# Mixing the first group's two middle chunks in halves of the targets, at score tiles 18 to 25

### Which function is being tuned?

```python
msg = h_neigh[None, :, :] + E[edge_types]
q = (h_target @ Wq.T + bq).reshape(Bt, H, DH)            # 512 x 8 x 16
k = (msg @ Wk.T + bk).reshape(Bt, Bn, H, DH)
v = (msg @ Wv.T + bv).reshape(Bt, Bn, H, DH)
scores = jnp.einsum('bhd,bnhd->bhn', q, k) / np.sqrt(DH).astype(np.float32)
mask = adjacency[:, None, :] == 0
scores = jnp.where(mask, jnp.float32(-1000000000.0), scores)
attn = jax.nn.softmax(scores, axis=-1)
attn = jnp.where(mask, jnp.float32(0.0), attn)
out = jnp.einsum('bhn,bnhd->bhd', attn, v).reshape(Bt, d)
return out @ Wo.T + bo
...
x = _layernorm(x + _L0_gnn_ref(x, L0_gnn_h_neigh, adj, adj, ...), axis=-1)
```

### Which lines change?

The four chunks of the first group were mixed whole, after shifted tiles 19, 23, 25 and 27. Now chunk 0 follows tile 18, chunk 1 follows tiles 20 and 21 in two halves of 256 targets, chunk 2 follows tiles 22 and 23 in halves, and chunk 3 follows tile 25. The halves write the same PSUM bank as before. The copy of the mixed bank after exponential 28 and all other engines' programs stay.

```diff
 LEAD = 8
-MIX_AFTER = (19, 23, 25, 27)
+
+MIX_AFTER = {18: (0,), 20: (1, 0), 21: (1, 1), 22: (2, 0), 23: (2, 1), 25: (3,)}
 COPY_AFTER = 28
...
-            def mix(g, c):
+            def mix(g, c, half=None):
...
                 for piece in range(pieces):
                     cols = slice(piece * T // pieces, (piece + 1) * T // pieces)
+                    ps = mixed_ps[g][piece]
+                    if half is not None:
+                        cols = slice(half * T // 2, (half + 1) * T // 2)
+                        ps = ps[:, cols]
                     for j in range(GROUP):
                         h = GROUP * g + j
-                        last = nc.tensor.matmul(mixed_ps[g][piece][j * LANE:(j + 1) * LANE, :], values[:, c, h, :],
-                                                probs[:, h, c, cols], start=first, stop=end)
+                        last = nc.tensor.matmul(ps[j * LANE:(j + 1) * LANE, :], values[:, c, h, :],
+                                                probs[:, h, c, cols], start=first, stop=end,
+                                                skip_group_check=half is not None)
...
                 col_tile(s)
-                for c, after in enumerate(MIX_AFTER):
-                    if s == after:
-                        mix(0, c)
+                if s in MIX_AFTER:
+                    mix(0, *MIX_AFTER[s])
```

### Where does the old version spend its time?

The page is one execution under the profiler, slowest core; times in us unless marked ns, Lnnn a source line. Parts: engine busy times, 40 slices in busy tenths (PEclk is TensorE's granted clock), DMA queues, the critical chain, the costliest instruction groups (busy, mean ns, idle before and its releaser), DMA issues.

```text
span 57.5 us, 876 instructions
## 1 busy us (share of the span) xinstructions
PE 46.9 (81%) x268; PEld 20.0 (35%) x268; DVE 39.8 (69%) x111; ACT 32.9 (57%) x60; POOL 31.1 (54%) x32
## 2 busy tenths in 40 slices
PE   1999879998719499999988999989999699989000
PEld 0342155441103145635223232332213467468000
DVE  2003896869328999956897893897999994166640
ACT  4300264965406745198598989858498990523600
POOL 2998392291001898967818888894957950000000
PEclk9999999999999999999999999999999999999999
DMA  0789999977999500000000000000000000000033
GB/s 0 184 335 237 339 325 404 338 198 234 261 214 194 111 0 0 0 6 0 0 0 0 11 0 0 0 0 0 6 0 0 0 0 11 0 0 0 0 89 93
DMA packets 4038, 5.17 MB, mean 90 GB/s; under 512 B 401, under 2 KB 2578, under 8 KB 4034
## 3 DMA queue, kind: packets, MB, share of 16 engines
q1 hardware_dynamic: 3762, 4.40, 27.2%
q0 software_dynamic: 272, 0.72, 4.6%
HBM read 3.28 MB, written 0.26 MB: 62 GB/s over the span
## 4 chain that ended last, share of the span: by engine, by line
PE 53%; ACT 16%; DVE 12%; DMA 9%; issue 4%; DVEq 1%; ACTq 0%
PE col_ps L377 9%; DMA stacks<-parts 9%; PE row_ps L334 7%; PE mix_ps L402 7%; PE row_ps L402 6%; PE misc_ps L312 5%; ACT probs L537 5%; PE misc_ps L355 4%; ACT stacks L530 4%; PE col_ps L436 3%; ACT parts L504 3%; PE col_ps L380 3%; DVE neg_max L620 3%; PE mix_ps L344 3%; DVE masked L632 2%
## 5 line engine op out<-in xcount | busy, mean ns | idle before, releaser
L300 POOL TENSOR_TENSOR probs<-probs,adj_cols 128x512 int32<-128x512 int32 x16 | 20.8, 1298 | 11.3 <-ACT probs L537 10.0
L632 DVE CUSTOM_DVE_ANT_0 masked<-row_ps,bias_rows 128x512 bf16<-128x512 f32 x32 | 21.2, 687 | 6.7 <-PE row_ps L334 6.6
L537 ACT ACTIVATE probs<-col_ps 128x512 f32<-128x512 f32 x32 | 17.3, 603 | 5.0 <-PE col_ps L377 4.0
L377 PE MATMUL col_ps<-stacks 98*128 98x512 bf16 x32 | 12.0, 384 | 0.8 <-ACT probs L537 0.3
L334 PE MATMUL row_ps<-stacks 96*128 96x512 bf16 x26 | 9.8, 382 | 1.6 <-DMA stacks<-parts 1.6
L530 ACT CAST stacks<-misc_ps 2x512 bf16<-2x512 f32 x8 | 4.6, 577 | 4.8 <-PE misc_ps L355 4.8
L377 PEld LDWEIGHTS col_ps<-stacks 98*128 98x128 bf16 x32 | 3.1, 97 | 8.5 <-ACT probs L537 3.2
L334 PE MATMUL row_ps<-k_whole,q_first 128*128 128x512 f32 x12 | 6.0, 610 | 0.0
L647 DVE SCALAR_TENSOR_TENSOR probs<-probs,adj_cols 128x512 f32<-128x512 f32 x4 | 4.6, 1219 | 0.0
L334 PEld LDWEIGHTS row_ps<-stacks 96*128 96x128 bf16 x26 | 2.5, 98 | 5.9 <-DMA stacks<-parts 2.4
L380 PE MATMUL col_ps<-bias_cols,identity_b 128*128 128x512 bf16 x12 | 4.6, 380 | 0.0
(11 more groups left out here) (80 smaller groups left out, 56.5 us busy)
## 6 DMA issues: line engine op xcount, KB each, us to landing
adj_rows<-adj SPq DMA_DIRECT2D x4, 256.0 KB, 5.7
adj_cols<-adj_t SPq DMA_DIRECT2D x1, 1024.0 KB, 8.6
stacks<-parts SPq DMA_DIRECT2D x8, 128.0 KB, 4.5
stacks<-parts POOLq DMA_DIRECT2D x4, 128.0 KB, 3.6
q_in<-q_pack SPq DMA_DIRECT2D x1, 321.5 KB, 3.0
k_in<-k_pack SPq DMA_DIRECT2D x1, 321.5 KB, 3.6
x_rows<-x SPq DMA_DIRECT2D x1, 256.0 KB, 4.0
out<-normed SPq DMA_DIRECT2D x2, 128.0 KB, 1.8
```

The lines of the kernel that those rows point to most:

```text
L300: nc.gpsimd.tensor_tensor(words, words, adj_cols[:, c, :], ALU.mult).then_inc(edges_kept_by_pool, 1)
L377: last = nc.tensor.matmul(ps, keys[0:SHIFTED_ROWS, h, c * PARTS:(c + 1) * PARTS], queries[0:SHIFTED_ROWS, h, :], start=True, stop=masked_l ...
L537: nc.scalar.activation(probs[:, h, c, :], col_ps[:, s % COL_BANKS, :], ACT.Exp, scale=SCORE_SCALE).then_inc(exps_done, 1)
L632: nc.vector.tensor_tensor_reduce(out=masked[:, i % MASKED_SLOTS, :], in0=row_ps[:, i % ROW_BANKS, :], in1=bias_rows[:, t, :], scale=-1.0, ...
```

### What were the times without the change?

| what | value |
|---|---|
| median of 3 executions | 60.62 us (60.2 to 65.96) |
| profiled execution: its time, its span | 59.73 us, 57.5 us |
| granted TensorE clock in it | 0.999 |
| PE busy | 46.9 us (81%), 268 instructions |
| DVE busy | 39.8 us (69%) |
| ACT busy | 32.9 us (57%) |
| POOL busy | 31.1 us (54%) |

### What was expected?

The end was taken to follow TensorE's in-order issue of row tile 31, with VectorE unpaused behind it. Terms 0.88 - 0.35 + 0.2 + 0.2 made it 0.9 us later; forecast 61.4 us, range 60.6 to 62.1 us.

### What happened to the run time?

The kernel now needs 3.5% more time.

| what | before | after |
|---|---|---|
| median of 4 executions | 60.41 us | 63.75 us |
| executions whose granted clock is on record and near 1.00 | 59.73 us (0.999) | 61.84 us (1.000), 62.27 us (0.983) |
| profiled execution: its time, its span | 59.73 us, 57.5 us | 68.05 us, 65.8 us |

The ratio is 1.035, with a 95% interval of 1.023 to 1.046: slower by about 2.1 us. Many executions of both kernels have a stretch at TensorE's lower clock, and comparisons of times leave them out.

A forecast was written before the change was run, and what follows sets the result against it.

The forecast's parts named there:

- the sum: Ahead of row tile 31 on TensorE: 0.88 - 0.35 + 0.2 + 0.2 = 0.9 us later, also for masks and second group's mixing.
- The halves cost no more per column: Mixing ahead of row tile 31: a half takes 0.47 us, so four halves and chunk 0 add 0.88 us.
- three more returns to the scores: TensorE's changes between float32 and bf16 matmuls, about 0.1 us each, come twice more ahead of row tile 31: 0.2 us.
- shifted tile 20's wait for ScalarE: Chunk 0 precedes the turning of head 5, ScalarE gets those maxima about 1 us later, tile 20 waits about 0.2 us.
- TensorE's gap ahead of the turning of head 6's maxima: TensorE's gap of about 0.35 us before that turning is given back, as smaller chunks follow the whole one.
- the end follows row tile 31: Step 24: TensorE's issue of row tile 31 sets the end, VectorE working without pause behind it; 0.9 us later.
- The way to the other side: Last mask beside GpSimd shortens, VectorE recovers about 1 us or more: 60.0, at best 59.3 us; over 2% faster at 0.07.

### Why was the prediction wrong?

**Direction right, size and path wrong.** The prediction said a small loss, 61.4 us from 60.6 us and at most 62.1 us, because TensorE, in program order, would issue row tile 31 later by 0.9 us, and the masks and the second group's mixing would follow. Measured was a ratio of 1.035 (1.023 to 1.046), a loss of about 2.1 us: 61.84 us against 59.73 us at a granted clock of 1.00. That 61.84 us lies below 62.1 us is no support for the sum: the forecast started from 60.6 us and added 0.8 us, and the loss is more than twice that. Between the two traces the second group's mixing came 2.04 us later: row tile 31 came 1.63 us later, and 0.41 us was added behind it.

**The term that was mis-sized: the price of a half.** "The halves cost no more per column" took 0.47 us for a half, from a run of 56 such matmuls in a row. Alone between score matmuls a half took 0.57 us, which is 0.40 us more for the four; and each of the five bursts ahead of row tile 31 lengthened the score matmul behind it from 0.22 to 0.32 us, three more than before, where the prediction had counted two. The terms as measured: mixing 3.27 against 1.99 us, +1.28 us (predicted 0.88); three more returns to the scores, +0.30 us (predicted 0.20); shifted tile 20's wait for ScalarE, +0.30 us (predicted 0.2; with chunk 0 put back after tile 19 row tile 31 came 0.30 us earlier). TensorE's gap ahead of the turning of head 6's maxima, given back by the change, is the difference to 1.63 us, 0.25 us (predicted 0.35).

The Trainium skill, "TensorEngine Tiling (Array Packing)", section "Key Properties", says that changing the tiling mode drains TensorE. The mixing writes bands of 32 partitions and the scores all 128, and each change cost about 0.1 us here, in and out, which is in line with it; that it is the tiling mode and not the change of type from bf16 to float32 was not tried.

**The step that failed: the end follows row tile 31.** The prediction read VectorE's 7 us behind row tile 31 as a fixed block of work that starts when row tile 31 is there. It is not. The block begins with VectorE's last cut, a subtraction of four columns that takes 0.17 us where nothing holds it. It lasted 0.69 us before and 1.11 us after, as it ended with GpSimd's mask of tile 23. That tile starts when exponential 23 is done, and ScalarE makes exponentials 22 and 23 behind its copy of head 6's maxima, which waits for the turning of these maxima on TensorE. The extra mixing delayed that turning by 2.06 us; GpSimd's tile 23 came 2.05 us later, and the second group's mixing 2.04 us.

Two runs test it. With GpSimd's tile 23 cut to 16 of 512 targets the cut took 0.17 us, the two mask biases behind it took 0.76 us in place of 1.82 us, and the mixing started 1.17 us earlier, with row tile 31 unmoved. With only the turning of head 6 issued two steps earlier, row tile 31 unmoved again, GpSimd's tile came 0.76 us earlier and so did, within 0.01 us, the cut's end and the mixing; the ratio to before was 1.013 (1.000 to 1.025).

The Trainium skill, "SBUF — State Buffer", section "Who interferes with whom", says that a VectorE instruction with two SBUF inputs and a GpSimd instruction that reads SBUF exclude each other, and the second to start waits for the first to finish. The cut has two inputs in SBUF, and it ended 0.03 us behind GpSimd's tile in the run with the early turning and took 0.17 us where none was under way: by that rule, the trace agrees.

**The main cause** is the delay of 2.06 us in the turning of head 6's maxima, which VectorE meets as a wait for GpSimd's tile 23. The new order puts two and a half chunks of mixing, in four bursts, ahead of that turning, where one stood, and three chunks in five bursts ahead of row tile 31, where two stood. In all seven executions traced in which the cut waited, it ended 1.29 to 1.30 us behind the start of GpSimd's tile 23, while row tile 31 came anywhere between 7.44 and 9.09 us from the start of shifted tile 16; and wherever the turning kept its step, that tile started 2.18 to 2.19 us behind it. With chunks 1 and 2 in halves that end where the whole chunks had stood, row tile 31 was as early as before, and the turning, GpSimd's tile and the cut's end were all 0.41 us later.

Three partial returns to the old order fit this. With chunk 2 behind row tile 31 (and chunk 3 after tile 27) the turning came 0.67 us earlier, row tile 31 1.34 us and the mixing 1.20 us, the largest gain of the three. With chunks 1 and 2 whole the three came 0.74, 0.31 and 0.72 us earlier, and with chunk 0 back after tile 19 each came 0.30 us earlier. Their gains for the mixing sum to 2.22 us, more than the 2.04 us lost, so they overlap and are not to be added.

**The way to the other side** was that VectorE gets back what it waits for GpSimd because the two are out of step. VectorE does wait for GpSimd, but here it waited 0.41 us more, and the last mask, which was to become shorter, took 1.76 us in both kernels.

**What stays open.** In the run with chunks 1 and 2 in halves that end where the whole chunks had stood, the mixing came 1.52 us later than before. 1.1 us of it is one wait more in VectorE's masks: GpSimd's tile 27 and VectorE's second mask began 0.03 us apart, and the mask waited; in the changed kernel they began 0.02 us apart, and GpSimd waited. How often an execution goes which way was not measured, so no partial return has a price that holds for every order in which the two engines take turns.

### What carries over to other kernels?

In an engine that runs in program order, a piece of work that is off the path is priced by what it delays behind it: list the next hand-over to each other engine (here a row tile for VectorE and a turning for ScalarE), count the work ahead of each, and follow each to where the engines meet again. Price a split from a burst that stands alone, with its way in and out, not from the steady rate of a long run of the same matmuls. And where an instruction lasts several times what it takes elsewhere (here 0.69 and 1.11 us against 0.17 us), look at which other engine's instruction ends at the same moment: its duration may be a wait, and leaving that other instruction out shows whether it is.

### What did the runs show of the hardware?

- VectorE's cut of 128x4 took 0.17 us with GpSimd idle and up to 1.12 us beside a GpSimd mask of about 1.3 us; in six kernels it ended 1.29 to 1.30 us behind that mask's start. The two mask biases took 0.76 us in the kernel with the short tile and 1.82 us in the changed one.
- With the same instructions on VectorE, one of its masks took 0.68 us or about 1.76 us, by which of VectorE and GpSimd got ahead. The second group's mixing began 4.71 to 4.73 us behind the end of the cut in five kernels, where one of the three masks ahead of it waited (two in the kernel with the early turning, whose mask biases did not wait), 5.8 us in two kernels, and 4.49 us in the kernel with the short tile, where TensorE did not wait for the masks.
- TensorE's granted clock in the traces was at its level of 2.4 GHz or fell to 1.2 GHz for a stretch ahead of the first mixing, and in some of them again in the last slices. In the changed kernel's profile TensorE had waited 1.95 us for a transfer until 17.28 us, and from 20.6 us on the score matmuls followed each other at 0.43 us instead of 0.22 us, until 36 us. The kernel before was granted 0.999 in its profile with a wait of 1.59 us at that place. The Trainium skill, "TensorE: Matmul & The Clock Gate", section "What's actually happening", says that the gate follows how busy the engine has been; these traces agree with it so far as a wait stands ahead of the fall, and they do not show what tips one execution and not the next.
